# Two convolution layers on eight cores: stages interleaved by tile, grouped convolution one image later

## The chip, the cores and the metric

The kernel runs on the 8 cores of one Trainium2 chip, 4 images of 32 on each; the cores share nothing. The metric is the device time of the slowest core in microseconds. A core has TensorE (PE, the matmul array), VectorE (DVE), ScalarE (ACT), GpSimd (POOL) and SyncE (SP), whose queue issues every DMA. Each engine runs its own list of instructions in order; semaphores are what joins them.

## What is computed

Input x is (32, 512, 48, 48), float32. Both layers normalise over 32 groups of 16 channels first and add a residual.

```python
f = relu(einsum('oc,nchw->nohw', Wc, x) + bc)          # A: 512 -> 128 channels
gk = relu(mean(x) @ Wc.T + bc) * Wkk + bkk             # 3x3 gates from means
sk = relu(einsum(Wc, max over 3x3 cells of x) + bc)    # 3x3 gates from maxima
dynW = relu(einsum(Wck, stack(gk, sk)) + bck)          # 128x128x3x3 kernel per image
y = conv3x3(f, dynW) + b_ad                            # B
x = x + einsum('oc,nchw->nohw', Wf, y) + bf            # C, 128 -> 512; x inside is gn(x)
x = x + grouped_conv3x3(gn(x), kernels, groups=32)     # D
```

## The kernel before

An image is 4 chunks of 128 partitions and 2304 pixels, and 5 tiles (10, 10, 10, 10 and 8 rows; 480 or 384 columns). Float32 accuracy comes from splits: every operand is a high and a low part, and each product is three matmuls (`three`, L1099 to L1101). Stages of an image n on PE:

- A, `a_split`: 5 tiles x 4 chunks x 3 matmuls. ACT makes the high part of x minus the group mean (`x_high`, L529), DVE the low part (`x_low`, L952), through a ring of 5 units. ACT adds the bias and applies relu (`f_whole`, L538), DVE makes the high image (`f_high`, L961), POOL the low image (`f_low`, L465).
- B, `b_tile`: 9 taps x 3 matmuls per tile with kernels that depend on the image (`dyn_kernels`, `dyn_high`, `dyn_low`). ACT and DVE split the result (`y_high` L546, `y_low` L971).
- C, `c_unit`: 20 units of 3 matmuls, chunk by chunk; DVE adds each into x (`residual`, L979), with sums for the statistics; ACT takes squares (`square`, L557).
- D, `d_pair`: 16 pairs of groups per image, 48 matmuls each (L1206); DVE scales and adds (`output`, L991).

In step n PE runs all of A, all of B, and then D pairs of image n-1 between C units of image n. Statistics of image n+1 (`moments` on DVE L782 and, for two chunks, ACT L570 and L575; `maxima` L791) and of the result of C (`x1_means` to `x1_scales`) run beside, joined by small matmuls on PE.

Between C and D a chunk goes through: `normalised` (ACT, L503), `high_half` (ACT, L517, float16 into hl), `low_half` (POOL, L453), `copy_v` (8 DMAs, L349, that shift and shuffle hl into vv), and D. `copy_t` (8 DMAs, L331) copies the chunk into its T slot, from which D's residual comes and where the result is stored from (`store`, L355). x has two slots per chunk, by the parity of the image. `load_x(n+1, c)` (L310) waits until `low_half(n-1, c)` has read its slot. hl is one buffer; chunk 3 uses fl_half in its place. SP's order is written out by hand in `step`; each list of ACT and DVE too. With `kernels` and `kernel_maximum` the grouped weights are scaled and split once, in image 0's step.

## Time and profile before

| | before |
|---|---|
| median of 3 runs | 488.69 us (488.44 to 489.4) |
| profiled execution | 488.56 us |
| its span on the slowest core | 486.8 us |
| spans of the cores | 474.5 to 486.8 us |
| busy: PE, DVE, ACT, POOL | 376.4, 291.4, 230.1, 123.3 us |

The table is read from the top: device time, then the traced core's time from first to last instruction, then how much of it each engine worked. A matmul's length holds its way through the array, so matmuls overlap, and the distance between starts says what one costs. A DMA has an issue on SP and a landing, some microseconds later.

### The profile page before, as it was taken

The numbers are of one execution on the slowest core, as the hardware profiler recorded it, in microseconds if no ns is written. First come the engines' busy times: TensorE is split into PE (matmuls) and PEld (weight loads), VectorE is DVE, ScalarE is ACT, GpSimd is POOL, SyncE is SP. The second block draws the span as 40 slices with busy tenths as digits, with TensorE's granted clock in tenths as the row PEclk, the third lists the DMA queues.
The fourth block names the chain that finished last, engine by engine and source line by source line (L and its number), as shares of the span: only waits on it lengthen the run. The fifth ranks groups of instructions, "written<-read, shape, count | busy, mean of one in ns | idle before, by whom it ended". The sixth has DMA issues, their size and how long they took to land.

```text
span 486.8 us, 9846 instructions; the slowest of 8 cores (474.5 to 486.8 us)
## 1 busy us (share of the span) xinstructions
PE 376.4 (77%) x4208; PEld 296.4 (61%) x4208; DVE 291.4 (60%) x586; ACT 230.1 (47%) x265; POOL 123.3 (25%) x55
## 2 busy tenths in 40 slices
PE   0788998704899999854799999863799999815975
PEld 0644886503578777733668877742668887614854
DVE  5767778965855479836793559846761167502433
ACT  4415700966762268516573269416573265512400
POOL 1032100240533370003143370003143370113510
PEclk9999999955899999978799999978799999957889
DMA  7994000300499529480996509570994024899998
GB/s 220 290 348 172 0 1 0 98 1 1 108 224 222 151 90 266 150 288 4 225 314 154 185 15 266 161 275 13 240 242 107 0 81 124 258 219 309 266 259 300
DMA packets 34591, 80.86 MB, mean 166 GB/s; under 512 B 4881, under 2 KB 21266, under 8 KB 30578
## 3 DMA queue, kind: packets, MB, share of 16 engines
q1 hardware_dynamic: 34546, 80.22, 58.4%
q8 instruction: 33, 0.54, 0.5%
q14 instruction: 12, 0.10, 0.1%
HBM read 21.94 MB, written 18.87 MB: 84 GB/s over the span
## 4 chain that ended last, share of the span: by engine, by line
PE 43%; SPq 21%; DMA 11%; DVE 11%; issue 8%; ACT 6%; POOL 1%; ACTq 0%; DVEq 0%
PE pbd L1206 12%; SPq L349 10%; SPq L331 9%; PE pbd L1099 7%; PE pbd L1101 6%; PE pbd L1100 6%; DVE xs L952 4%; DMA out<-big 3%; DMA big<-x 3%; PE pac L1099 3%; DMA vv<-hl 2%; PE pac L1100 2%; PE pac L1101 2%; DVE mx L791 2%; DMA vv<-fl_half 1%
## 5 line engine op out<-in xcount | busy, mean ns | idle before, releaser
L1206 PE MATMUL pbd<-vv,k_h 64*64 64x288 f16 x1792 | 93.3, 300 | 27.5 <-DMA vv<-fl_half 23.2
L453 POOL TENSOR_TENSOR hl<-big,hl 128x2304 f16<-128x2304 f32 x11 | 48.7, 4429 | 178.0 <-ACT hl L517 178.0
L991 DVE SCALAR_TENSOR_TENSOR big<-pbd,kout,big 128x576 f32<-128x576 f32 x64 | 51.9, 813 | 56.1 <-PE pbd L1206 55.7
L1206 PEld LDWEIGHTS pbd<-vv,k_h 64*64 64x64 f16 x1792 | 50.6, 110 | 42.7 <-DMA vv<-fl_half 24.1
L1099 PE MATMUL pbd<-fh,dynh 128*128 128x480 f32 (+1 forms) x180 | 68.8, 382 | 2.1 <-DVE xs L971 1.2
L1206 PE MATMUL pbd<-vv,k_l 64*64 64x288 f16 x896 | 69.2, 298 | 0.0
L1101 PE MATMUL pbd<-fh,dynl 128*128 128x480 f32 (+1 forms) x180 | 68.8, 382 | 0.0
L952 DVE SCALAR_TENSOR_TENSOR xs<-big,by_chunk,xs 128x480 fp32r<-128x480 f32 (+1 forms) x60 | 58.0, 1007 | 17.9 <-ACT xs L529 17.8
L1100 PE MATMUL pbd<-fl,dynh 128*128 128x480 f32 (+1 forms) x180 | 68.6, 381 | 0.0
L979 DVE SCALAR_TENSOR_TENSOR big<-pac,cols,big 128x480 f32<-128x480 f32 (+1 forms) x80 | 51.2, 696 | 14.6 <-PE pac L1101 14.6
L971 DVE SCALAR_TENSOR_TENSOR xs<-pbd,cols,xs 128x480 fp32r<-128x480 f32 (+1 forms) x20 | 13.9, 697 | 63.6 <-ACT xs L546 63.6
L1099 PE MATMUL pac<-xs,wch 128*128 128x480 f32 (+1 forms) x60 | 27.2, 453 | 30.4 <-issue 24.2
L529 ACT ACTIVATE xs<-big,by_chunk 128x480 fp32r<-128x480 f32 (+1 forms) x60 | 37.5, 672 | 23.5 <-PE pac L1101 23.4
L791 DVE TENSOR_REDUCE mx<-big 128x3 f32<-128x768 f32 x48 | 42.6, 944 | 3.2 <-DMA big<-x 3.2
L546 ACT ACTIVATE xs<-pbd,cols 128x480 fp32r<-128x480 f32 (+1 forms) x20 | 12.7, 641 | 60.8 <-PE pbd L1101 60.8
L1099 PEld LDWEIGHTS pbd<-fh,dynh 128*128 128x128 f32 x180 | 34.0, 189 | 8.7 <-issue 1.6
L1099 PEld LDWEIGHTS pac<-xs,wch 128*128 128x128 f32 x60 | 13.0, 216 | 40.8 <-issue 27.6
L503 ACT ACTIVATE big<-big,b_t,s_t 128x2304 f32<-128x2304 f32 x16 | 36.8, 2300 | 1.5 <-DVE b_t L945 1.4
L1100 PEld LDWEIGHTS pbd<-fl,dynh 128*128 128x128 f32 x180 | 33.9, 189 | 5.8
L1101 PEld LDWEIGHTS pbd<-fh,dynl 128*128 128x128 f32 x180 | 33.9, 188 | 5.7
L1099 PE MATMUL pac<-xs,wfh 128*128 128x480 f32 (+1 forms) x80 | 32.1, 401 | 2.5 <-DVE xs L971 1.3
L465 POOL TENSOR_TENSOR fl<-vv,fh 128x480 fp32r<-128x480 f32 (+1 forms) x20 | 25.4, 1272 | 33.2 <-DVE fh L961 33.2
(159 smaller groups left out, 612.0 us busy)
## 6 DMA issues: line engine op xcount, KB each, us to landing
big<-big SPq DMA_DIRECT2D x128, 144.0 KB, 4.0
big<-x SPq DMA_DIRECT2D x15, 1152.0 KB, 8.5
out<-big SPq DMA_DIRECT2D x15, 1152.0 KB, 7.8
vv<-hl SPq DMA_DIRECT2D x80, 156.5 KB, 3.5
vv<-fl_half SPq DMA_DIRECT2D x32, 156.5 KB, 3.6
big<-kw SPq DMA_DIRECT2D x1, 2048.0 KB, 34.1
fh_half<-hl SPq DMA_DIRECT2D x8, 156.5 KB, 5.4
xs_half<-fl_half SPq DMA_DIRECT2D x8, 156.5 KB, 5.3
```

The costliest lines, as they stand in the source:

```text
L331: sp.dma_start(t_at(n, c)[64 * m + q:64 * m + 64:4, :].rearrange("p (j m) -> p j m", j=GQ), x_at(n, c)[:, lo:lo + HALF_PLANE]).then_inc(t_ ...
L349: sp.dma_start(v_at(n, c)[64 * h + cr:64 * h + 64:4, :, :, :].rearrange("p j s m -> p j (s m)"), hl_at(n, c)[h::2, lo:lo + 2 * WINDOW]).th ...
L453: pool.tensor_tensor(hl_data(n, c, 1), x_at(n, c).rearrange("p (q a w) -> p q a w", q=4, w=HW), hl_data(n, c, 0), ALU.subtract).then_inc(h ...
L529: act.activation(in_planes(xs_at(0, i, m)), x_tile(n, c, t), ACT.Identity, bias=negm[:, c:c + 1]).then_inc(xs_hi, 1)
L791: ins = vec.tensor_reduce(mx[:, c, 3 * band:3 * band + 3], cells[:, :, :, band * CELL:(band + 1) * CELL, :], AX.XYZ, ALU.max)
L952: vec.scalar_tensor_tensor(out=in_planes(xs_at(1, i, m)), in0=x_tile(n, c, t), scalar=negm[:, c:c + 1], in1=in_planes(f32(xs_at(0, i, m))) ...
L979: vec.scalar_tensor_tensor(out=x_tile(n, c, t), in0=in_planes(pac[:, u % C_BANKS, 0:TILES[t][1] * W]), scalar=cols[:, FINAL][:, c:c + 1], ...
L991: vec.scalar_tensor_tensor(out=dst, in0=acc, scalar=kout[:, 2:3], in1=dst, op0=ALU.mult, op1=ALU.add).then_inc(out_done, 1)
L1099: pe.matmul(acc, high_w, high_x, start=start, stop=False)
L1100: pe.matmul(acc, high_w, low_x, start=False, stop=False)
L1101: return pe.matmul(acc, low_w, high_x, start=False, stop=stop)
L1206: ins = pe.matmul(acc, w_[64 * h:64 * h + 64, p, tap, :], v[64 * h:64 * h + 64, j, low, rows, kc:kc + HW], start=tap == 0 and term == 0, s ...
```

## The change

The three stages are no longer run one after the other. A, B and C of an image are interleaved tile by tile, B in thirds (3 taps each), with pairs of D between them, D of image n-1 running from pair 0 to 11 in step n and its pairs 12 to 15 in step n+1. For this:

- A's input is x itself, not x minus the mean: ACT splits it by a copy (`x_high`), POOL subtracts (`x_low`). The mean's share and bc become a row vector `brow`, added by one more matmul per tile. ACT writes the high image straight from PSUM (`f_high`), DVE the low one (`f_low`).
- All moments are on DVE. The squares of the result of C are taken in three parts as tiles come.
- hl serves all four chunks (fl_half only for image 3). T has 3 slots instead of 4, used in turn, and `copy_t` is split in two halves.
- C runs over the four chunks of a tile and shares its 4 banks with D. A has one bank, B two, which the dynamic kernels use too.

Its core, with removed functions left out:

```diff
-        big = sb("big", [P, 12, PX])
+        big = sb("big", [P, 8 + T_SLOTS, PX])
...
-            return big[:, c if n == N - 1 else 8 + c, :]
+            return big[:, c if n == N - 1 else 8 + (Q * n + c) % T_SLOTS, :]
...
+            def copy_t(n, c, m):
+                sp.wait_ge(x1_done, n * CUNITS + ((NT - 2) * Q if m == 0 else CUNITS))
+                if m == 0 and n == 0 and c < T_SLOTS:
...
+                elif m == 0:
+                    before = Q * n + c - T_SLOTS
+                    sp.wait_ge(stored[before % Q], (before // Q + 1) * 16)
+                for q in range(4):
+                    lo = q * PLANE + m * HALF_PLANE
+                    sp.dma_start(t_at(n, c)[64 * m + q:64 * m + 64:4, :].rearrange("p (j m) -> p j m", j=GQ),
+                                 x_at(n, c)[:, lo:lo + HALF_PLANE]).then_inc(t_in[c], 16)
...
+            def x1_out(n):
+                copy_t(n, 0, 1)
+                copy_t(n, 1, 0)
+                copy_t(n, 1, 1)
+                if n >= 1:
+                    store(n - 1, 3)
+                copy_v(n, 0)
+                if n + 2 < N:
+                    load_x(n + 2, 0)
+                copy_t(n, 2, 0)
+                copy_t(n, 2, 1)
             def step(n):
-                copy_v(n - 1, 0)
-                copy_t(n - 1, 1)
-                if n < N - 1:
-                    load_x(n + 1, 0)
-                if n >= 2:
-                    store(n - 2, Q - 1)
-                copy_t(n - 1, 2)
-                copy_t(n - 1, 3)
+                x1_out(n - 1)
+                more = n < N - 1
                 copy_v(n - 1, 1)
-                if n < N - 1:
+                if more:
                     load_x(n + 1, 1)
+                store(n - 1, 0)
+                copy_v(n - 1, 2)
+                copy_t(n - 1, 3, 0)
+                copy_t(n - 1, 3, 1)
+                if more:
                     load_x(n + 1, 2)
+                    store(n - 1, 1)
+                    copy_v(n - 1, 3)
                     load_x(n + 1, 3)
-                    copy_v(n - 1, 2)
-                    store(n - 1, 0)
-                    copy_t(n, 0)
-                    copy_v(n - 1, 3)
-                    store(n - 1, 1)
+                    copy_t(n, 0, 0)
                     store(n - 1, 2)
                 else:
-                    copy_t(n, 0)
-                    copy_v(n - 1, 2)
-                    copy_t(n, 1)
-                    store(n - 1, 0)
-                    copy_t(n, 2)
-                    copy_v(n - 1, 3)
-                    copy_t(n, 3)
-                    store(n - 1, 1)
-                    copy_v(n, 0)
-                    store(n - 1, 2)
-                    copy_v(n, 1)
-                    store(n - 1, 3)
-                    copy_v(n, 2)
-                    copy_v(n, 3)
+                    for c in range(3):
+                        copy_t(n, c, 0)
+            def last():
+                n = N - 1
+                copy_t(n, 0, 1)
+                copy_v(n - 1, 3)
+                copy_t(n, 1, 1)
+                copy_t(n, 2, 1)
+                copy_t(n, 3, 0)
+                copy_t(n, 3, 1)
+                copy_v(n, 0)
+                store(n - 1, 1)
+                copy_v(n, 1)
+                store(n - 1, 2)
+                copy_v(n, 2)
+                store(n - 1, 3)
+                copy_v(n, 3)
+                for c in range(Q - 1):
+                    store(n, c)
+                for p in range(PAIRS - PER_CHUNK, PAIRS):
+                    store_pair(n, p)
...
+            def x_low(n, units):
+                for i in units:
+                    t, c = divmod(i, Q)
+                    m = TILES[t][1] * W
+                    pool.wait_ge(xs_hi, AUNITS * (n - 1) + i + 1)
+                    pool.tensor_tensor(xs_natural(1, n, i), by_plane(x_tile(n, c, t)), f32(xs_natural(0, n, i)),
+                                       ALU.subtract).then_inc(xs_lo, 1)
+                x_low(n, range(XS_RING, 12))
+                low_half(n - 1, 0)
+                x_low(n, range(12, 16))
+                low_half(n - 1, 1)
+                x_low(n, range(16, 20))
+                low_half(n - 1, 2)
+                low_half(n - 1, 3)
+                if n + 1 < N:
+                    x_low(n + 1, range(XS_RING))
...
+            def x_high(n, units):
+                for i in units:
+                    t, c = divmod(i, Q)
+                    k = AUNITS * (n - 1) + i
+                    act.wait_ge(x_in[n % 2][c], (n // 2 + 1) * 16)
+                    if k >= XS_RING:
+                        act.wait_ge(a_mm, k - XS_RING + 1)
+                    act.activation(xs_natural(0, n, i), by_plane(x_tile(n, c, t)), ACT.Copy).then_inc(xs_hi, 1)
+            def f_high(n, t):
+                act.wait_ge(a_mm, AUNITS * (n - 1) + Q * (t + 1))
+                act.activation(by_parity(fh_image, t), pab[:, 0, 0:TILES[t][1] * W].rearrange("p (e a w) -> p e a w", e=2, w=W),
+                               ACT.Relu).then_inc(f_hi, 1)
+            def y_high(n, t):
+                act.wait_ge(b_mm, n * NT + t + 1)
+                reached(act, c_mm, Q * (n * NT + t - 1))
+                act.activation(ys_at(0, n, t).rearrange("p (c m) -> p c m", c=2),
+                               b_bank(n, t)[:, 0:TILES[t][1] * W].rearrange("p (m c) -> p c m", c=2), ACT.Identity,
+                               bias=cols[:, ADD]).then_inc(y_hi, 1)
+            def square(n, c, part):
+                if part == 0:
+                    act.wait_ge(x1_done, n * CUNITS + Q + c + 1)
+                    act.activation(cen[:, c:c + 1], sums[:, c, 0:1], ACT.Copy, scale=-1.0 / MAXW).then_inc(cen_done, 1)
+                    act.wait_ge(cen_done, n * Q + c + 1)
+                elif part == 1:
+                    act.wait_ge(x1_done, n * CUNITS + 3 * Q + c + 1)
                 else:
+                    act.wait_ge(x1_done, n * CUNITS + 4 * Q + c + 1)
+                lo, hi = SQUARED[part].start, SQUARED[part].stop
+                reached(act, sq_done, counted["squares"])
+                act.activation(in_planes(junk[:, 0:4 * (hi - lo)]), in_planes(x_at(n, c))[:, :, lo:hi], ACT.Square,
+                               bias=cen[:, c:c + 1], accum_out=m2[:, c, part:part + 1]).then_inc(sq_done, 1)
...
+            def a_tile(n, t):
...
+                pe.wait_ge(f_lo, n * NT + t)
+                if t == 0:
+                    pe.wait_ge(wc_done, n)
...
+                pe.matmul(acc, brow[0:33, :], ones_col[0:33, :].to_broadcast([33, m]), start=False, stop=True).then_inc(a_mm, 1)
...
+                for c in chunks:
+                    reached(pe, x1_done, n * CUNITS + Q * (t - 1) + c + 1)
+                    reached(pe, out_done, issued["d"] - (1 if c < 2 else 0))
...
+            def dyn_kernels(n, at):
...
+                if at == 2:
+                    pe.wait_ge(dyn_done, 3 * n + 2)
```

The lists of the other engines after the change, written short (image and tile in brackets; "n+1" items only if there is such an image, D of n-2 only from n = 2 on):

```
PE, image 0: as before up to A; B0; then per tile t: B t part 0, C t-1, B t parts 1, 2;
  at t = 4: group_mean(1) ahead of part 2, group_variance(1) after it, C4 chunk 0, kernel_inputs(1), C4 rest
PE, step n: A0, dyn 0, dyn 1, D12, x1 mean, D13, dyn 2, x1 variance, A1, D14, D15 (all D of n-2), B0.0, B0.1,
  A2, B0.2, B1.0, C0, B1.1, D0, D1 (of n-1), A3, B1.2, D2, D3, B2.0, C1, B2.1, A4, B2.2, D4, D5, B3.0, C2, B3.1,
  D6, D7, B3.2, D8, D9, B4.0, C3, B4.1, group_mean, B4.2, group_variance, D10, D11, C4 chunk 0, kernel_inputs, C4 rest
ACT, image 0: ..., y_high 0, 1, x_high(1, 0..4), y_high 2, kernels(0), square part 0 x4, y_high 3, kernels(1), y_high 4,
  root_first, square 0, 1 part 1, gate_rows, square 2, 3 part 1
ACT, step n: x_high 5, 6, square(n-1) 0, 1 part 2, f_high 0, square(n-1) 2, 3 part 2, dyn_high 0, 1, x_high 7, 8,
  root_second, x_high 9, normalised 0, dyn_high 2, f_high 1, x_high 10, 11, high_half 0, normalised 1, f_high 2,
  x_high 12, 13, y_high 0, x_high 14, 15, high_half 1, normalised 2, f_high 3, y_high 1, x_high 16..19, high_half 2,
  square part 0 x4, f_high 4, y_high 2, normalised 3, high_half 3, y_high 3, x_high(n+1, 0..4), square 0, 1 part 1,
  y_high 4, root_first(n+1), square 2 part 1, gate_rows(n+1), square 3 part 1
DVE, image 0: ..., moments(1,0), y_low 0, moments(1,1), residual 0, kernel_maximum, y_low 1, residual 1, moments(1,2),
  y_low 2, maxima(1,0), residual 2, kernel_scales, maxima(1,1), y_low 3, moments(1,3), maxima(1,2), residual 3,
  maxima(1,3), means and variances of 1, y_low 4, scaled(1), residual 4 chunk 0, gate_low, bias_low, residual 4 rest
DVE, step n: x1_means, f_low 0, output 12, x1_group_means, dyn_low 0, 1, output 13, x1_variances, x1_scales, f_low 1,
  dyn_low 2, output 14, 15 (of n-2), f_low 2, y_low 0, residual 0, moments(n+1,0), output 0, 1 (of n-1), f_low 3,
  maxima(n+1,0), y_low 1, output 2, 3, residual 1, moments(n+1,1), f_low 4, y_low 2, maxima(n+1,1), output 4, 5,
  residual 2, moments(n+1,2), output 6, 7, y_low 3, maxima(n+1,2), moments(n+1,3), output 8, 9, residual 3,
  maxima(n+1,3), means and variances of n+1, y_low 4, scaled(n+1), output 10, 11, residual 4 chunk 0, gate_low,
  bias_low, residual 4 rest
In step 3 PE and DVE run D0 to D3 of image 2 only; D4 to D15 of image 2 and D of image 3 follow after C.
```

## Rows read from the trace of the kernel before

**Rows 1.** The page: head, part 1, one line each of parts 5 and 6

```profile
span 486.8 us, 9846 instructions; the slowest of 8 cores (474.5 to 486.8 us)
...
PE 376.4 (77%) x4208; PEld 296.4 (61%) x4208; DVE 291.4 (60%) x586; ACT 230.1 (47%) x265; POOL 123.3 (25%) x55
...
L952 DVE SCALAR_TENSOR_TENSOR xs<-big,by_chunk,xs 128x480 fp32r<-128x480 f32 (+1 forms) x60 | 58.0, 1007 | 17.9 <-ACT xs L529 17.8
...
big<-x SPq DMA_DIRECT2D x15, 1152.0 KB, 8.5
```

**Rows 2.** Stages (us): length, busy PE, PEld, DVE, ACT, POOL; clock, DMA share, GB/s

```profile
47.50:119.70 72.20, 48.93 (x217) 39.18 (x217) 55.02 (x117) 37.89 (x47) 11.29 (x6) 0.85 0.06 17
119.70:234.00 114.30, 92.72 (x1044) 72.60 (x1045) 75.30 (x146) 60.47 (x71) 33.06 (x11) 0.92 0.61 166
234.00:343.00 109.00, 91.30 (x1044) 72.54 (x1044) 71.98 (x146) 57.88 (x69) 28.91 (x12) 0.92 0.62 178
```

**Rows 3.** Order of time, PE inside B: start, length, what

```profile
48.34 0.39 PE L1099 MATMUL pbd<-fh,dynh 128*128 128x480 f32 x1
48.56 0.39 PE L1100 MATMUL pbd<-fl,dynh 128*128 128x480 f32 x1
```

**Rows 4.** Order of time, DVE in the tail: outputs of back-to-back D pairs

```profile
442.82 0.82 DVE L991 SCALAR_TENSOR_TENSOR big<-pbd,kout,big 128x576 f32<-128x576 f32 x1 [0.71 <-PE pbd L1206]
444.35 0.82 DVE L991 SCALAR_TENSOR_TENSOR big<-pbd,kout,big 128x576 f32<-128x576 f32 x1 [0.71 <-PE pbd L1206]
```

**Rows 5.** Stages around the end of image 1's step

```profile
222.00:234.00 12.00, 1.98 (x50) 1.33 (x50) 7.99 (x9) 5.16 (x8) 4.43 (x1) 0.76 0.21 59
234.00:237.00 3.00, 2.99 (x8) 2.54 (x9) 1.22 (x2) 0.91 (x2) 0.00 (x0) 0.50 1.03 212
```

**Rows 6.** Order of time, SP's queue: start, length, issues

```profile
261.09 5.03 SPq L349 DMA_DIRECT2D vv<-hl  x8
...
437.60 6.96 SPq L349 DMA_DIRECT2D fh_half<-hl  x8
...
464.74 5.03 SPq L349 DMA_DIRECT2D vv<-fl_half  x8
```

**Rows 7.** Order of time, POOL

```profile
47.04 1.14 POOL L465 TENSOR_TENSOR fl<-vv,fh 128x480 fp32r<-128x480 f32 x1 [0.34 <-DVE fh L961]
...
101.07 4.06 POOL L448 TENSOR_TENSOR k_l<-big,k_h 128x2048 f16<-128x2048 f32 x1 [2.18 <-ACT k_h L625]
...
240.35 1.56 POOL L465 TENSOR_TENSOR fl<-vv,fh 128x480 fp32r<-128x480 f32 x1
...
256.63 4.43 POOL L453 TENSOR_TENSOR hl<-big,hl 128x2304 f16<-128x2304 f32 x1 [3.00 <-ACT hl L517]
271.49 4.44 POOL L453 TENSOR_TENSOR hl<-big,hl 128x2304 f16<-128x2304 f32 x1 [10.43 <-ACT hl L517]
```

**Rows 8.** Order of time, ACT: the high_half that waited for the landing

```profile
269.28 2.13 ACT L517 ACTIVATE hl<-big 128x2304 f16<-128x2304 f32 x1 [2.51 <-DMA vv<-hl]
```

**Rows 9.** Groups by line and shape: count, busy us, mean ns, idle before

```profile
L979 DVE SCALAR_TENSOR_TENSOR big<-pac,cols,big 128x480 f32<-128x480 f32 x64 | 43.0, 718 | 14.6 <-PE pac L1101 14.6
L791 DVE TENSOR_REDUCE mx<-big 128x3 f32<-128x768 f32 x48 | 42.6, 944 | 3.2 <-DMA big<-x 3.2
...
L557 ACT ACTIVATE fh<-big,by_chunk 128x2304 fp32r<-128x2304 f32 x12 | 26.8, 2230 | 0.5 <-ACT by_chunk L553 0.2
...
L782 DVE BATCH_NORM_STATS2 bst<-big 128x6 f32<-128x384 f32 x48 | 22.8, 546 | 6.3 <-DMA big<-x 6.3
...
L754 DVE TENSOR_REDUCE kout<-big 128x1 f32<-128x4096 f32 x1 | 4.4, 4410 | 0.0
```

**Rows 10.** DMA issues of one step, 218 to 335: KB each, us to landing

```profile
big<-x SPq DMA_DIRECT2D x4, 1152.0 KB, 5.6
```

**Rows 11.** Order of time, DVE around image 0's statistics

```profile
99.59 0.16 DVE L911 TENSOR_TENSOR vb<-vb 128x4 f32<-128x4 f32 x1
101.11 4.03 DVE L913 TENSOR_TENSOR vb<-by_chunk 128x4 f32<-128x4 f32 x1 [1.36 <-ACT by_chunk L553]
```

859 lines of the change are left out of this document (462 added, 397 removed).

## The prediction

> **What bounds the kernel now.** I read the page's head first: the cores span 474.5 to 486.8 us, the profile is of the slowest, and TensorE is busy 77% of it, VectorE 60%; no engine is full [rows 1]. Then the same core cut at the program's milestones: the head up to the first B matmul (47.5 us), image 0's B and C up to image 1's first A matmul (72.2), the steps of images 1 and 2 (114.3 and 109.0, starts at 119.7 and 234.0) and, from 343.0, image 3 with the tail (143.8) [rows 2]. In the step of 109.0 TensorE is busy 91.3. Its matmuls follow each other at 0.227 us (B, 480 columns) [rows 3] and a D pair at 1.53 [rows 4]. So a step's array work at full clock is at most 0.227 x (108 + 0.8 x 27) = 29.4 for B, 13.1 each for A and C (60 matmuls), 16 x 1.53 = 24.5 for D: 80 us. The change aims at the 29 between 80 and 109: the idle gap at a step's end (PE busy 1.98 of 12), the half clock right after it [rows 5], A paced by ACT and DVE, and D waiting for transfers.
>
> Second question: what else limits a step if the array's order no longer does? The chain of chunks. A chunk of image n-1 goes normalised, high_half, low_half, copy_v, landing; only low_half frees the x slot that load_x(n+1, c) writes, and with one hl buffer the next high_half waits for the landing of the V copy before it. The trace shows one round undelayed: low_half ends at 261.06, copy_v issues from 261.09 to 266.12, the next high_half starts at 269.28, its low_half ends at 275.93. A round is 14.9 us [rows 6 to 8].
>
> **The changes with one answer.** x_low leaves DVE: 58.0 us in three images [rows 1], 19.3 per step. ACT loses four moment passes per image, each like a square's 2.23, and DVE gains their bn_stats, 12 x 0.546 = 6.6 [rows 9]. DVE falls from 72 per step [rows 2] to about 61, ACT from 58 to about 51. POOL gains 20 x_low, which the trace lacks there; the nearest row is f_low on the same size, 1.14 undisturbed and 1.56 beside DVE [rows 7]. I take 1.14, 23 us per step, bounds 18 (low_half's 4.43 for 2304 elements, by size) and 31, hidden in POOL's idle time (28.9 busy of 109 [rows 2]). If POOL falls behind ACT, each A tile waits for its four units' lag. The bias as a row product: five matmuls of 0.23 per image, between 0 and 1 us. None of this lies on the path found below; I cost it at nothing.
>
> **Head.** The third dyn product now shares a bank with the second and waits for its DVE evacuation, behind two casts and a POOL f_low: +1.8, first B matmul at 49.4.
>
> **Image 0.** ACT has y_high(0,3) behind kernels(0) (two passes over 2048 elements, 2.0 each by the square's 2.23 for 2304) and the four first parts of squares. kernels(0) waits for kernel_scales, which DVE reaches only after moments, three residuals (43.0 for 64 units) and the kernel maximum of 4.41 [rows 9]. Adding in DVE's order from y_low(0,0) at 57.0: moments 22.8/8 = 2.85, residual 4 x 0.65, maximum 4.4 give 66.8; y_low, residual (c_tile 1 ends 70.1), moments give 73.9; y_low 2 at 75.7, maxima 42.6/16 = 2.65, residual (c_tile 2 ends 78.9), scales: 81.6. ACT: + 4.0 + 4 x 1.45 (a 960-element part: an estimate, 960/2304 of the 2.23, and 0.5 for fixed costs and its small copy) + 0.6 = 91.9. DVE: y_low 92.6, moments, maxima, residual, maxima (2.85 + 3 x 2.6) 103.3, group statistics 2.6, the last part of B with y_high and y_low 3.3, scaled 2.7, gates and the rest of C 3.5: A(1) starts at 115.5, against 119.7. In between the array idles 8 us twice.
>
> **Steps 1 and 2.** Times t from the first A matmul. The last residual ends at t = 2.3. ACT's second part of square 3 (and 2, in step 1) is still queued after the gates, then x_high 5 and 6, then the four third parts: 6 to 8. From 8: variance on DVE with one wait for POOL 1.4, matmul 0.6, root 0.3, six dependent scales 1.4 to 2, and 0.4 for an x_high ahead of normalised: 12.5, with 1 us for hops (+1.5 in step 2 for outputs 12 and 13; that step lacks one late square, so I take the same). normalised 2.3, dyn_high, f_high and two x_high 2.6, high_half 2.1, low_half 4.4: chunk 0 ends at 24. Two rounds of 14.9: chunk 2 ends at 53.8. Now **three T slots** matter: copy_t of chunk 3 needs the slot of chunk 0, so it stands in SP's queue behind copy_v of chunk 2. 5.0 for issuing each [rows 6], 4 to land: normalised(3) can begin at 68, and with 2.3 + 2.1 + 4.4 low_half(3) ends at 77. copy_v 5, load_x 0.6, landing 6.5 (between the 5.6 of a steady step and the 8.5 of the whole run [rows 1, 10]): the last chunk of image n+1 is there at t = 89. DVE stands in its queue at moments(n+1, 3), and behind it wait outputs 8 and 9, through them c_tile(3) (the banks are shared with D), residual(3), the last maxima, group_mean, which PE waits for ahead of the last part of B, and group_variance. After the landing: moments 2.85, output 0.8, c_tile and residual 3.8; 2 more because the array was idle for some 12 us and restarts at half clock [rows 5]; maxima 2.6, statistics 3, B's part with y and root 3, scaled 2.7, outputs and the first C unit 1.6, kernel inputs 1.5, C 2.6: 26.5. Step = 89 + 26.5 = 115.5, against 114.3 and 109.0. What the interleaving gains in the array is idle time waiting for this load. Image 2 starts at 231, image 3 at 346.5.
>
> **Image 3 and tail.** No loads. ACT's y_high(3,3) stands behind normalised(3), which waits for the T copy (t = 68): c_tile(3) at 74, C ends at 86. Statistics 6.5, then normalised, high, low: 101. SP has 28 issues queued ahead of copy_v(3,0), copy_v(2,3) among them: 28 x 0.63 = 18, 104 [rows 6]. V issue and landing 8.2: D(3,0) at 112. The other three chunks are paced by hl and issue as before, where the first V issue ended at 444.6 and the fourth at 469.8 [rows 6], 25.2 later: last V at 137, four pairs and output 7, store 3.5: 147.5, against 143.8.
>
> **Sum.** 49.4 + 66.1 + 115.5 + 115.5 + 147.5 = 494.0 of span, against 486.8. The profiled execution lasted 488.56, 1.8 more than its span, and the median is 488.69, 0.1 from it. Forecast 495.8.
>
> **Rivals.**
> *A, the load isn't what ends last (faster).* For: each wait in my chain is one that the trace has only partly; x_high, y_high and f_high could run ahead, the gap of 12 us would shrink, and transfers land earlier. Against: the round of 14.9 is measured, the SP order is fixed. With load 3 landed at 76 to 78, as with a T copy that doesn't delay it, a step is 103, the array restarts warm, and image 3 gains 4 of its wait for T: 494.0 - 2 x 12.5 - 4 = 465 of span, 466.8 us. Chance 0.34.
> *B, the port of DVE and POOL (slower).* In the trace a 4-element tensor_tensor of DVE takes 4.03 us while POOL's subtraction of k_l runs from 101.07 to 105.13, and ends with it, against 0.16 elsewhere [rows 7, 11]. The Trainium skill, "SBUF — State Buffer", section "Who interferes with whom", says that a DVE instruction with two SBUF inputs and a GpSimd one that reads SBUF exclude each other for the whole instruction; the trace agrees. The x1 statistics (some 10 such operations) now lie beside the five x_low at t = 2 to 12, and those of scaled beside x_low(n+1). I have 1 us for this in the 12.5. If each of 10 waits for most of an x_low (1.14), a step gets 8 longer, decided from the point where POOL has one ready at each link: 3 x 8 more, 518 of span, 519.8 us. Chance 0.12.
> *C, it cancels (same).* The chain is there but 2 us shorter per round than worked out in a step or two: 487 of span, 488.7 us. Chance 0.09.
> My forecast, 489 to 507 us, has 0.45.
>
> **How the numbers follow.** Faster than -0.2%: A and a sliver of the forecast's own spread, 0.36; same (within 0.2%, about what a measurement tells from no change) 0.08; slower 0.56. The range takes in the middle of A and most of B: 465 to 517.
>
> **What would show it.** Right: image 1's A starts near 115; DVE idle for 5 to 12 us ahead of moments(n+1, 3) with big<-x as releaser; PE idle at t = 78 to 90 in steps 1 and 2 with the clock halved after it; steps of 112 to 119; the T copy of chunk 3 issued after the third V copy. Wrong: steps near 100 with PE busy over 85%, or POOL x_low of over 1.5 us with A waiting for it, or small DVE operations of 1 us and more at every link (B). The number most in doubt is t = 12.5 to 24, the chain's start: each us there moves the sum by three.

## The result, and the profile after

Four runs of the changed kernel take 503.3 to 506.1 us, median 504.0, against 489.0 before: a ratio of 1.0315 (95% interval 1.0281 to 1.035). It is slower. The forecast was 495.8. In some executions one half of the chip shows a lower clock and the time is some per cent longer; the medians and ratios here and below are those of the other runs.

The page of the changed kernel, its head, part 1, and from part 5 the groups whose idle time grew or went (columns as in [rows 1]):

```profile
span 502.9 us, 10155 instructions; the slowest of 8 cores (494.1 to 502.9 us)
...
PE 388.4 (77%) x4223; PEld 311.7 (62%) x4223; DVE 261.0 (52%) x597; ACT 207.4 (41%) x302; POOL 163.9 (33%) x94
...
L467 POOL TENSOR_TENSOR xs<-big,xs 128x480 fp32r<-128x480 f32 (+1 forms) x60 | 69.9, 1194 | 131.9 <-ACT xs L528 131.9
...
L1166 PE MATMUL pcd<-xs,wfh 128*128 128x480 f32 (+1 forms) x80 | 35.4, 442 | 52.7 <-DVE big L1006 36.3
```

Against [rows 1] VectorE has 30 us less to do and ScalarE 23, GpSimd 41 more; x_low costs 1.19 us on GpSimd. C's first matmuls waited 36.3 us for VectorE's outputs (L1006). The order of time in the step of image 1 shows where that is. SyncE first (start, length, issues), then VectorE, then TensorE:

```profile
171.38 5.03 SPq L330 DMA_DIRECT2D vv<-hl  x8
176.52 6.12 SPq L305 DMA_DIRECT2D big<-big  x8
182.68 0.60 SPq L287 DMA_DIRECT2D big<-x  x1
192.35 0.35 SPq L336 DMA_DIRECT2D out<-big  x1
194.25 5.75 SPq L330 DMA_DIRECT2D vv<-hl  x8
200.05 0.58 SPq L287 DMA_DIRECT2D big<-x  x1
...
207.83 2.86 DVE L796 BATCH_NORM_STATS2 bst<-big 128x6 f32<-128x384 f32 x6 [11.95 <-DMA big<-x]
...
211.56 0.74 PE L1166 MATMUL pcd<-xs,wfh 128*128 128x480 f32 x1 [14.68 <-DVE big L1006]
```

V copy of chunk 2, T copy of chunk 3 behind it, V copy of chunk 3, then the load of image 2's chunk 3. VectorE stands 12 us at moments(2, 3) until it lands at 207.8, and TensorE 14.7 us behind outputs 8 and 9 and their banks. The step began at 116.9, so the landing is at t = 90.9 (forecast 89).

The table cuts every core's span at the same milestones (first B matmul, first A matmul of images 1, 2 and 3, C's last matmul, end) and gives the median over the eight cores. The forecast's terms stand for the slowest core.

| us | head | image 0 | step 1 | step 2 | image 3 to C's end | C's end to the end | span |
|---|---|---|---|---|---|---|---|
| before | 46.1 | 72.1 | 112.7 | 108.8 | 67.1 | 76.8 | 483.1 |
| after | 47.5 | 66.3 | 114.8 | 113.8 | 83.8 | 70.7 | 498.3 |
| after, profiled core | 49.3 | 67.6 | 114.8 | 113.6 | 84.0 | 73.7 | 502.9 |
| forecast | 49.4 | 66.1 | 115.5 | 115.5 | 86 | 61.5 | 494.0 |

The loss is in image 3 (+16.7 up to C's end, -6.1 after it) and in the steps (+2.1, +5.0); image 0 gained 5.8. The tail of the profiled core, SyncE and then TensorE:

```profile
432.53 7.27 SPq L330 DMA_DIRECT2D xs_half<-hl  x8
439.85 12.35 SPq L305 DMA_DIRECT2D big<-big  x16
452.30 5.03 SPq L330 DMA_DIRECT2D fh_half<-fl_half  x8
...
460.64 0.70 PE L1285 MATMUL pcd<-fh_half,k_h 64*64 64x288 f16 x8 [11.41 <-DMA fh_half<-fl_half]
...
473.93 0.44 PE L1285 MATMUL pcd<-vv,k_h 64*64 64x288 f16 x5 [1.51 <-issue]
...
481.25 0.32 PE L1285 MATMUL pcd<-vv,k_l 64*64 64x288 f16 x3 [2.30 <-issue]
...
493.34 0.44 PE L1285 MATMUL pcd<-xs_half,k_l 64*64 64x288 f16 x1 [2.41 <-issue]
```

The 24 issues from 432.53 to 452.20 take 0.82 us each, where I had 0.63. And TensorE stops inside D pairs, "issue" being named, which is no wait that the profile shows; there are four such stops here, 7.3 us in all (the third, of 1.13 us, ends at 486.65).

### The profile page after: what moved, and what is told of

It is laid out like the page before. It is cut to its first block, busy times and chain, and to the rows that moved or that the text cites. A ratio compares the mean times of both kernels' runs of the same rounds, so it can differ in the third digit from the quotient of the medians.

```text
span 502.9 us, 10155 instructions; the slowest of 8 cores (494.1 to 502.9 us)
## 1 busy us (share of the span) xinstructions
PE 388.4 (77%) x4223; PEld 311.7 (62%) x4223; DVE 261.0 (52%) x597; ACT 207.4 (41%) x302; POOL 163.9 (33%) x94
## 4 chain that ended last, share of the span: by engine, by line
PE 32%; DVE 16%; SPq 15%; DMA 13%; ACT 10%; POOL 7%; issue 5%; ACTq 0%
SPq L330 9%; DMA big<-x 6%; PE pcd L1285 6%; PE pab L1166 5%; POOL hl L450 5%; SPq L305 5%; PE pab L1168 5%; PE pab L1167 5%; DMA big<-big 4%; DVE big L994 3%; DVE mx L805 3%; PE pcd L1166 2%; PE pcd L1195 2%; ACT hl L517 2%; DVE bst L796 2%
## 5 line engine op out<-in xcount | busy, mean ns | idle before, releaser
L467 POOL TENSOR_TENSOR xs<-big,xs 128x480 fp32r<-128x480 f32 (+1 forms) x60 | 69.9, 1194 | 131.9 <-ACT xs L528 131.9
L1285 PE MATMUL pcd<-vv,k_h 64*64 64x288 f16 x1664 | 81.9, 288 | 3.4 <-issue 2.6
L1006 DVE SCALAR_TENSOR_TENSOR big<-pcd,kout,big 128x576 f32<-128x576 f32 x64 | 50.9, 813 | 50.0 <-PE pcd L1285 49.9
L1166 PE MATMUL pcd<-xs,wfh 128*128 128x480 f32 (+1 forms) x80 | 35.4, 442 | 52.7 <-DVE big L1006 36.3
L1166 PE MATMUL pab<-fh,dynh 128*128 128x480 f32 (+1 forms) x180 | 73.1, 406 | 2.0 <-DVE dynl L906 2.0
L1168 PE MATMUL pab<-fh,dynl 128*128 128x480 f32 (+1 forms) x180 | 70.5, 392 | 0.0
L1167 PE MATMUL pab<-fl,dynh 128*128 128x480 f32 (+1 forms) x180 | 70.3, 391 | 0.0
L1285 PE MATMUL pcd<-vv,k_l 64*64 64x288 f16 x832 | 64.4, 287 | 2.3 <-issue 2.3
L994 DVE SCALAR_TENSOR_TENSOR big<-pcd,cols,big 128x480 f32<-128x480 f32 (+1 forms) x80 | 52.3, 696 | 18.7 <-PE pcd L1168 18.5
L1285 PEld LDWEIGHTS pcd<-vv,k_h 64*64 64x64 f16 x1664 | 49.0, 106 | 13.6 <-issue 8.7
L1166 PEld LDWEIGHTS pcd<-xs,wfh 128*128 128x128 f32 x80 | 17.6, 220 | 59.2 <-issue 35.5
L564 ACT ACTIVATE junk<-big,by_chunk 128x960 f16<-128x960 f32 (+1 forms) x48 | 44.8, 933 | 15.1 <-DVE big L994 13.0
```

What stands on the lines that cost most here:

```text
L467: pool.tensor_tensor(xs_natural(1, n, i), by_plane(x_tile(n, c, t)), f32(xs_natural(0, n, i)), ALU.subtract).then_inc(xs_lo, 1)
L564: act.activation(in_planes(junk[:, 0:4 * (hi - lo)]), in_planes(x_at(n, c))[:, :, lo:hi], ACT.Square, bias=cen[:, c:c + 1], accum_out=m2[: ...
L994: vec.scalar_tensor_tensor(out=x_tile(n, c, t), in0=in_planes(pcd[:, c, 0:TILES[t][1] * W]), scalar=cols[:, FINAL][:, c:c + 1], in1=x_tile ...
L1006: vec.scalar_tensor_tensor(out=dst, in0=acc, scalar=kout[:, 2:3], in1=dst, op0=ALU.mult, op1=ALU.add).then_inc(out_done, 1)
L1166: pe.matmul(acc, high_w, high_x, start=start, stop=False)
L1167: pe.matmul(acc, high_w, low_x, start=False, stop=False)
```

## The experiments

Each was run three rounds or more, beside the kernel before on the same chip (its medians there: 489.1 to 491.5). The milestones, medians over the cores of one profiled execution each; k5 and k6 have the same steps and differ by 4.5 us in step 1, so a difference of less than that in a single step says little by itself. The five executions that leave the changed kernel's steps alone (after, e3, e5, k2, t1) have 114.8 to 117.4 and 113.7 to 115.3. The last column is the median of a kernel's runs, and a profiled execution can lie off it (e1's took 492.3):

| us | image 0 | step 1 | step 2 | image 3 to C's end | C's end to the end | span | time, median |
|---|---|---|---|---|---|---|---|
| after | 66.3 | 114.8 | 113.8 | 83.8 | 70.7 | 498.3 | 504.0 |
| e1 moments late | 66.1 | 108.6 | 108.3 | 83.8 | 71.0 | 487.2 | 497.3 |
| e2 no T copy 3 | 67.1 | 112.6 | 109.3 | 76.1 | 70.8 | 485.4 | 493.1 |
| e6 load first | 66.7 | 111.8 | 109.2 | 83.8 | 69.5 | 489.9 | 498.6 |
| e7 y first | 67.0 | 120.2 | 119.4 | 77.0 | 71.4 | 502.0 | 509.3 |
| e4 on before | 72.1 | 121.4 | 120.9 | 85.4 | 79.0 | 525.9 | 533.6 |
| e3 V copy ahead | 67.6 | 117.4 | 115.3 | 83.8 | 70.8 | 500.4 | 505.0 |
| e5 no stores | 67.4 | 115.5 | 115.0 | 83.7 | 67.4 | 496.1 | 501.1 |
| k2 T on ScalarE | 67.6 | 115.6 | 113.7 | 83.8 | 67.8 | 495.5 | 503.1 |
| t1 both | 67.4 | 115.8 | 114.0 | 84.0 | 66.7 | 495.6 | 503.1 |
| e8 six edits | 65.4 | 108.6 | 108.6 | 77.6 | 74.5 | 483.6 | 489.2 |
| k1 five edits | 65.3 | 106.0 | 104.6 | 76.5 | 71.7 | 472.4 | 479.2 |
| k3 x1 statistics too | 65.4 | 110.6 | 109.2 | 77.8 | 70.4 | 481.6 | 488.0 |
| k5 C ahead | 65.4 | 102.5 | 105.6 | 79.0 | 70.4 | 472.0 | 479.7 |
| k6 k5, T on ScalarE | 66.2 | 107.0 | 107.3 | 78.9 | 68.2 | 476.8 | 483.0 |

### What ends a step: e1, e2, e6, e7

**e1.** VectorE, in step(n):

```diff
                     maxima(n + 1, 2)
-                    moments(n + 1, 3)
                     output(n - 1, 8)
                     output(n - 1, 9)
                 residual(n, 3)
                 if more:
+                    moments(n + 1, 3)
                     maxima(n + 1, 3)
```

> The changed kernel with one edit: the moments of the next image's chunk 3 stand behind residual(n, 3) in VectorE's queue, so outputs 8 and 9, C's tile 3 and its residuals no longer wait for the chunk's load. Theory (the load of chunk 3 is what ends a step's free time; everything behind it in VectorE's queue is on the path): two outputs of 0.82 and about 3.8 of C and residuals leave the path, 5 us less in each of the steps of images 1 and 2, 494 us against 504. Rival (the array's own order or ScalarE paces the step, the wait for the load is only the last of several): under 1 us per step, 502 to 504 us. In neither case does the time from image 3's first A matmul to the end (157.6) move.

Measured: 6.2 and 5.5 us less in the two steps, nothing elsewhere; 497.3 us, 7 less than the changed kernel, where the theory had 10. The array now waits in another place:

```profile
206.72 2.86 DVE L796 BATCH_NORM_STATS2 bst<-big 128x6 f32<-128x384 f32 x6 [7.66 <-DMA big<-x]
...
213.01 0.59 PE L1295 MATMUL ps<-mv,ind 128*128 128x4 f32 x2 [13.06 <-DVE mv L851]
```

Both outputs and C's tile 3 were done when the load landed; what is left is the load itself. The load is the last wait, as forecast.

**e6.** SyncE, in step(n):

```diff
                     store(n - 1, 1)
-                    copy_v(n - 1, 3)
                     load_x(n + 1, 3)
+                    copy_v(n - 1, 3)
```

> The changed kernel with one edit in SyncE's steps: load(n+1, 3) is issued ahead of the V copy of chunk 3 instead of behind it (both wait for the same low_half). Theory (this load is what the steps of images 1 and 2 wait for): its issue comes 5.8 us earlier, its landing 4 to 6 (it now shares the engines with the V copy), each of the two steps loses 4 to 6 us, 493 to 496 against 504; image 0 and the tail don't move. Rival (the load competes with the V copy and lands little earlier, or the step is held by another wait right behind it): under 2 us per step, 500 to 504.

Measured: 3.0 and 4.6 us less in the steps, 498.6 us, between the theory (4 to 6 each) and the rival. On core 0 the load is issued at t = 75.6 instead of 83.2 and is there at 83.9 instead of 90.9:

```profile
193.12 0.33 SPq L287 DMA_DIRECT2D big<-x  x1
193.55 6.56 SPq L330 DMA_DIRECT2D vv<-hl  x8
...
201.44 2.86 DVE L796 BATCH_NORM_STATS2 bst<-big 128x6 f32<-128x384 f32 x6 [6.28 <-DMA big<-x]
```

VectorE's idle time falls from 11.95 to 6.28 us, and core 0's step by 5.5; in the median less reaches the step's end.

**e7.** ScalarE, in step(n):

```diff
+                y_high(n, 3)
                 normalised(n - 1, 3)
                 high_half(n - 1, 3)
-                y_high(n, 3)
```

> The changed kernel with one edit in ScalarE's steps: y_high(n, 3) stands ahead of normalised(n-1, 3) and high_half(n-1, 3) instead of behind them. Theory (two waits in a row: ScalarE's for the T copy of chunk 3 delays C's tile 3 in every step, but in the steps of images 1 and 2 the load of x lands later and hides that, in image 3 nothing hides it): steps 1 and 2 within 1 us, image 3's stretch from its first A matmul to C's end 84 to 76 us, and what follows it unchanged, 496 us. Rival 1 (the gain in image 3 is given back in the tail, where SyncE has the V copy of image 2's chunk 3 and the T copies): 502 to 504. Rival 2 (C's tile 3 also sets the steps): 5 us less in each of them too, 486.

Measured: image 3 up to C's end 77.0 against 83.8, as the theory had it; but the steps grew by 5.4 and 5.6 us, on all eight cores, and the whole is slower, 509.3. No theory had that. ScalarE (core 0, whose step 1 began at 117.3), then SyncE:

```profile
190.79 0.66 ACT L548 ACTIVATE xs<-pab,cols 128x480 fp32r<-128x480 f32 x1 [14.83 <-PE pab L1168]
191.35 2.30 ACT L504 ACTIVATE big<-big,b_t,s_t 128x2304 f32<-128x2304 f32 x1
193.68 2.14 ACT L517 ACTIVATE hl<-big 128x2304 f16<-128x2304 f32 x1
...
205.41 0.58 SPq L287 DMA_DIRECT2D big<-x  x1
```

normalised(0, 3) now stands behind a y_high that waits 14.8 us for B's tile 3; by the changed kernel's t of 68.4 it could have begun at 185.7. The load goes out at t = 88.1 instead of 83.2, and the step is longer by about that. So of a wait put ahead of a link of the chunk's chain the part counts that outlasts the link's own readiness, here 5.7 us of 14.8, and TensorE pays it at the step's end, several engines away from where it was put.

**e2.** SyncE, in copy_t (`scrap` is a new tile), and chunk 3 issued with chunk 2 in x1_out; VectorE waits for store 0 ahead of output 12:

```diff
+                if n < N - 1 and c == 3:
+                    for q in range(4):
+                        sp.dma_start(scrap[:, 32 * m + 8 * q:32 * m + 8 * q + 8], cols_in).then_inc(t_in[c], 16)
+                    return
```

> The changed kernel without the T copies of chunk 3 of images 0 to 2 (eight transfers of 4 KB into an unused tile stand in their place, issued with the other T copies, so chunk 3's residual is wrong); the same three T slots. Theory (with three slots the T copy of chunk 3 waits behind the V copy of chunk 2 and holds normalised(3), and through it low_half(3), the V copy and load(n+1, 3)): low_half(3) ends some 8 us earlier, the load lands at t = 82 instead of 91, the steps of images 1 and 2 lose 7 to 9 us each, and image 3 some 4 of its wait for T: 484 to 488 us against 504. Rival 1 (the array's order bounds the step): 502 to 504. Rival 2 (the V copy of chunk 3 is held by something else, the array's D pairs or the hl buffer): the wait moves to there and the steps lose under 3 us each, 498 to 504.

Measured: 2.2 and 4.5 us in the steps, where I expected 7 to 9, and 7.7 in image 3, where I expected 4. ScalarE in step 1 (begun at 117.6):

```profile
176.37 2.30 ACT L509 ACTIVATE big<-big,b_t,s_t 128x2304 f32<-128x2304 f32 x1
182.80 2.14 ACT L522 ACTIVATE hl<-big 128x2304 f16<-128x2304 f32 x1 [4.14 <-DMA vv<-hl]
```

normalised(0, 3) runs at t = 58.8, 9.6 us earlier than in the changed kernel, but high_half(0, 3) waits for the V copy of chunk 2 to leave the one hl buffer: the wait that rival 2 named, while the time, 493.1, lies between it and the theory. The slot's price in a step is about half of what I gave it or less, because the buffer's round stands right behind it. The run also leaves out the transfers of these T copies, and how much of the gain is theirs isn't separated.

### The chain in the kernel before: e4

```diff
                     gate_rows(n + 1)
-                    normalised(n, 0)
+                    for i in range(2, XS_RING):
+                        x_high(n + 1, i)
                     dyn_high(n + 1)
+                    normalised(n, 0)
                     high_half(n, 0)
-                    for i in range(2, XS_RING):
-                        x_high(n + 1, i)
...
-                if n:
-                    low_half(n - 1, 0)
                 for t in range(NT):
                     f_low(n, t)
+                if n:
+                    low_half(n - 1, 0)
```

> The kernel before with two edits and none of the change's others: ScalarE makes the high halves of units 2 to 4 of the next A and the dyn kernels ahead of normalised(0) and high_half(0), and GpSimd makes low_half(0) behind the f_lows instead of ahead of them. In its trace the array stands idle from 222 to 234 until the dyn kernels' low part is done, which waits behind an x_low that a low_half of GpSimd blocks. Theory (this gap is the array's main loss and can be closed without interleaving): steps 2 and 3 lose 6 to 9 us each, image 1's some 3, about 470 us against 489, faster than both kernels. Rival (the chunk chain, normalised, high_half, low_half, V copy, load, paces this kernel too; delaying its first link by 5 to 8 us moves every load and D pair by as much): 486 to 493 us.

Measured: 533.6 us, 9% slower than before (ratio 1.0899, 1.0854 to 1.0945); both theories were far off, the rival in size alone. Step 2 on core 0: low_half of chunk 0 on GpSimd, then ScalarE, then TensorE in B:

```profile
261.45 4.43 POOL L453 TENSOR_TENSOR hl<-big,hl 128x2304 f16<-128x2304 f32 x1
...
279.50 2.31 ACT L503 ACTIVATE big<-big,b_t,s_t 128x2304 f32<-128x2304 f32 x1 [19.42 <-DMA big<-big]
...
289.53 0.74 PE L1099 MATMUL pbd<-fh,dynh 128*128 128x480 f32 x1 [17.80 <-DVE xs L971]
```

It starts 17.6 us behind the step's first A matmul (243.82); in the kernel before it starts 8.5 us ahead of it:

```profile
225.50 4.43 POOL L453 TENSOR_TENSOR hl<-big,hl 128x2304 f16<-128x2304 f32 x1 [43.16 <-ACT hl L517]
```

The V copy of chunk 0 goes out behind this low_half, and the T copy of chunk 1 behind that V copy; ScalarE stands 19.4 us at normalised(1) until the T copy lands, and y_high and B stand behind it: 17.8 us of idle array, and 18 us more in image 3. The gap itself did close (the array waits 2.4 us ahead of image 2's A), so the idle gap of [rows 5] was the price of an early start of the chain, and cheap. The edit delays the chain by 26 us, far more than the gap's length; an order that shortens the gap without that delay wasn't tried.

### The tail: e3, e5, k2, t1

**e3.** SyncE, in last():

```diff
                 copy_t(n, 2, 1)
+                copy_v(n, 0)
                 copy_t(n, 3, 0)
                 copy_t(n, 3, 1)
-                copy_v(n, 0)
```

> The changed kernel with one edit in SyncE's tail: the V copy of image 3's chunk 0 is issued ahead of the eight T copies of chunk 3 instead of behind them. Theory (the queue of T copies is what the first V copy of the tail waits for: its issue began at 452.3 where its low half was ready at about 445): 8 issues of 0.63 us, 5 us, leave the path, all four V issues and the D pairs move with it, the stretch from C's end to the last D goes from a median of 64.8 us over the cores to 60, 499 us. Rival (the following chunks are paced by normalised, high_half and low_half, and by transfers in crowds): only the first pairs come earlier, under 1.5 us are left at the end, 502.5 to 504.

Measured: 70.8 us from C's end to the end, as after; 505.0. SyncE on core 1:

```profile
439.76 5.70 SPq L305 DMA_DIRECT2D big<-big  x8
445.99 5.52 SPq L330 DMA_DIRECT2D fh_half<-fl_half  x8
451.61 4.94 SPq L305 DMA_DIRECT2D big<-big  x8
456.60 1.22 SPq L336 DMA_DIRECT2D out<-big  x1
457.91 7.38 SPq L330 DMA_DIRECT2D vv<-hl  x8
```

The first V copy comes 6 us earlier, the second at 457.9, where core 1 of the changed kernel has it at 457.4, the same issues in another order:

```profile
457.43 7.04 SPq L330 DMA_DIRECT2D vv<-hl  x8
```
The rival is right on the time, not on the reason: it is SyncE's own queue, in which no pause is longer than 0.6 us up to the end of the third V issue.

**e5.** The same function, without `store(n - 1, 1)`, `store(n - 1, 2)` and `store(n - 1, 3)`, the last waits lowered by one store each.

> The changed kernel without the stores of image 2's chunks 1 to 3 (3 of its 19 output transfers, 3.5 MB, which the changed kernel issues between the V copies of image 3; those outputs are missing). Theory (the tail's 10 us over my forecast are the transfers' crowd: V issues of 6 to 7.4 us instead of 5, gaps of the array in the middle of a D pair in which nothing that the profile shows was waited for, and the half clock after one of 4 us): the last V issue ends 2 to 3 us earlier, the gaps inside the pairs of image 3 shrink from 7.4 us to under 2, the span loses 6 to 9 us, 495 to 498 against 504. Rival (the D pairs are held by the chain normalised, high_half, low_half, issue, whatever the transfers do; the gaps have another cause): 502 to 504 with the gaps as they are.

Measured: 3.3 us less after C's end, 501.1 us; the stops inside D pairs fall from 4.5 us (mean over the cores, 2.1 to 7.3) to 2.3, and there is one per core instead of two to four. That is half of the theory's 6 to 9 us, and with the time, 501.1, the run lies between theory and rival.

**k2.** SyncE's `copy_t(n, 3, 0)` and `copy_t(n, 3, 1)` leave last(); ScalarE has the same eight transfers:

```diff
                 for c in range(Q):
                     normalised(n, c)
                     high_half(n, c)
+                    if c == 0:
+                        copy_t_last()
```

> The changed kernel with one edit in the tail: image 3's eight T copies of chunk 3 are issued by ScalarE, behind high_half(3, 0), where it stands idle for 5.6 us, instead of by SyncE ahead of the first V copy. Theory (from C's end on SyncE's queue of 56 issues is what paces the tail: in the run with the first V copy moved ahead, the first D pair came 6 us earlier and the second V copy not at all, since SyncE is never idle from 433 to 472 us): first V issue 5 us earlier, second 2 to 3, last 3; the stretch from C's end to the last D 62 against 64.8, 501 us. Rival A (ScalarE pays for each issue and delays normalised of chunk 1): 503 to 506. Rival B (the transfers themselves are the bound, DMA share 1.05): V issues stretch to 7 us and the end doesn't move.

Measured: 2.9 us less after C's end (67.8 against 70.7), as the theory had it. The time, 503.1 (ratio to the kernel before 1.0252, 1.0156 to 1.0348), is the changed kernel's within the intervals; the profiled spans show it, and so does k6 against k5, where the order was already changed, with 2.2.

**t1** takes k2 and e5 together.

> The changed kernel with two cuts in the tail at once: the eight T copies of chunk 3 of image 3 are issued by ScalarE behind high_half(3, 0), and the stores of image 2's chunks 1 to 3 are left out (those outputs are missing). Each alone took 2.5 us from the stretch between C's end and the last D (median over the cores 64.8 to 62.3 and 62.4). Theory (two separate shares of the tail's excess over my forecast of 57 us: SyncE's queue of issues, each dearer while transfers crowd, and the array's stops every 128 matmuls for its instructions, which wait behind the transfers): the two add up, 59 to 60 us, with one stop of the array left; 497 to 499 us in all. Rival (both take away the same wait): 62, 501 us.

Measured: 66.7 us from C's end to the end, 1.1 less than k2 alone: the two don't add up. Up to the last D pair (to the start of its last row of matmuls, some 0.6 us before its end) it is 62.5 in the median, and the time is 503.1, both the rival's, but the cores fall into two sets. Three (1 to 3) have no stop of TensorE and need 57.3 to 58.7, close to the forecast (57 to the pair's end); five have one of 3 us and need 62.5 to 62.9. Core 0, the stop and the stages around it (us, busy by engine, granted clock, DMA share):

```profile
486.63 0.45 PE L1292 MATMUL pcd<-xs_half,k_l 64*64 64x288 f16 x1 [3.05 <-issue]
...
483.00:486.60 3.60, 0.58 (x19) 0.25 (x11) 0.69 (x1) 0.00 (x0) 0.00 (x0) 0.99 1.00 340
486.60:489.60 3.00, 2.97 (x52) 2.19 (x56) 0.82 (x1) 0.00 (x0) 0.00 (x0) 0.50 0.84 292
```

The stop costs 3 us and the half clock after it, 1.2 instead of 2.4 GHz, 1.5 more (half of the second row's 3.0). The cores without a stop then wait longer for their last stores, 7.2 to 8.6 us against 3.9 to 4.5, so that all eight end within 1.3 us of each other (65.9 to 67.2). Behind the array stand the transfers.

### Versions: e8, k1, k3, k5, k6

**e8** joins e1, e6, e7 and e3 with `y_high(0, 3)` ahead of `kernels(0)` and the squares in image 0, and moves image 2's stores behind the V copies of chunks 2 and 3.

> The changed kernel with six edits of order together: moments(n+1, 3) behind residual(n, 3) (as in the run of that edit alone, 6 us less per step), load(n+1, 3) ahead of the V copy of chunk 3, y_high(n, 3) ahead of normalised(n-1, 3), y_high(0, 3) ahead of the two passes over the kernels and the four squares in image 0, image 3's first V copy ahead of the T copies of chunk 3, and the stores of image 2 behind the third and fourth V copy of image 3. Theory (each wait is on the path by itself): image 0 7 us less, the steps of images 1 and 2 10 to 11 each, image 3 8 up to C's end, the rest 6: 460 to 464 against 504 and 489. Rival (behind the removed waits stands the round of the single hl buffer, 15 to 16 us per chunk, and the work of the array at 80 us per step plus the half clock): half of it is left, 475 to 482.

Measured: 489.2 us, ratio to the kernel before 0.9944, slower than both theory and rival. The steps stay at 108.6, e7's harm in them; the late stores cost 3 to 4 us at the end (74.5 against 70.7, and 71.7 in k1).

**k1** is e8 with the stores back in their places and e7's edit in image 3 alone:

```diff
+                if not more:
+                    y_high(n, 3)
                 normalised(n - 1, 3)
                 high_half(n - 1, 3)
+                if more:
+                    y_high(n, 3)
```

> The changed kernel with five edits of order: moments(n+1, 3) behind residual(n, 3); load(n+1, 3) ahead of the V copy of chunk 3; y_high(n, 3) ahead of normalised(n-1, 3) in image 3's step alone (in the combined run before it stood so in every step); y_high(0, 3) ahead of the kernels' passes in image 0; image 3's first V copy ahead of the T copies of chunk 3. Theory (in the run of y_high first the steps of images 1 and 2 grew by 5.5 us, because normalised(n-1, 3), high_half and low_half, and so the load, stood behind a wait for B's tile 3; the same 5 us were in the combined run's 108.6): steps of 103 to 105 us, image 3's 77 up to C's end, 467 to 470 us in all. Rival (108.6 is set by something else, the single hl buffer's round or the array): steps stay at 107 to 109, 474 to 479.

Measured: steps of 106.0 and 104.6, near the theory's 103 to 105; 479.2 us, faster than the kernel before (ratio 0.9767, 0.9657 to 0.9876; whether by more than 2% is left open), but some 10 us above the theory's sum and at the upper end of the rival's.

**k3** moves B's tile 4, C's tile 4, D pairs 10 to 15, the x1 statistics and normalised(n, 0) ahead of the next A.

> The changed kernel with the end of each step of images 1 and 2 put in another order on all engines: B's tile 4, D pairs 10 and 11 and C's tile 4 no longer stand behind the statistics of the next image's chunk 3, but ahead of them, where the array waits 13 us for the load; so the residuals, the statistics of x1, normalised(n, 0), high_half and low_half of chunk 0 come ahead of image n+1's first A matmul; D pairs 12 to 15 fill the waits of the statistics; besides load(n+1, 3) ahead of the V copy, y_high(0, 3) early in image 0 and image 3's first V copy early. Theory (the step is the chain from one load's landing to the next: 24 us of statistics and C, 12.5 to the chain's start, rounds of 15 to 16, load): C off the chain gives 5 us, the chain's start comes some 15 us earlier from the second step on: step 1 100 us, step 2 88 to 92, image 3 up to C's end 70 to 77, the rest as before: 440 to 455 us in all. Rival (the array's own work, 80 us at full clock, and the waits of A and B inside the step, for ScalarE and VectorE, are now the bound): steps of 98 to 102, 460 to 468. Rival 2 (the D pairs put ahead of the statistics wait for V copies that land later than now): slower, 480 and more.

Measured: 110.6 and 109.2, far from 88 to 92, and 488.0 us. The time is rival 2's (480 and more), but its reason isn't in the trace: in step 2 of core 0 TensorE has no wait of over 0.7 us for a V copy. It has none of over 0.7 us at all from 243 to 320 us, which is rival 1's picture, the array's own work, though with longer steps than its 98 to 102. In this step SyncE has

```profile
276.38 5.54 SPq L330 DMA_DIRECT2D vv<-hl  x8
282.01 5.06 SPq L305 DMA_DIRECT2D big<-big  x8
```

with the third V copy at t = 49, hardly earlier than the changed kernel's 54.5 although the first one went out 18 us earlier relative to A: high_half(1, 2) stands behind a y_high in ScalarE's queue and the T slot waits for outputs 0 to 3. At the step's end the x1 statistics wait for squares, and the next image's for them. A part of the chain started early is held at the next place where its order is tied to the array's.

**k5** moves B's tile 4, D pairs 10 and 11, C's tile 4 and the squares alone; **k6** adds k2's edit.

> The five edits of order of the run k1, and in the steps of images 1 and 2 B's tile 4, D pairs 10 and 11, C's tile 4 and the late squares ahead of the next image's moments of chunk 3, which wait for the load; the statistics of x1 stay in the next step. Theory (from the load's landing to the next A only moments, maxima, group statistics, scaled and the kernel inputs are left, some 13 us instead of 18): steps of 99 to 101 us against 105 to 106, 468 to 471 us in all. Rival (the array's own work ends at t = 85, as in the run with the x1 statistics moved too, and the load no longer counts): 102 to 105, 474 to 479.

> The kernel of k5 with the eight T copies of chunk 3 of image 3 issued by ScalarE behind high_half(3, 0). Theory: 2.5 us less than k5 from C's end to the last D. Rival (with the first V copy already ahead of these T copies SyncE's queue is no longer what the V copies wait for): the same as k5 within 1 us.

Measured: 479.7 (0.9793, 0.971 to 0.9876) and 483.0 us (0.9769, 0.9672 to 0.9866), the same as k1 within the intervals. k5's steps are 102.5 and 105.6. In step 1 on core 0 VectorE takes up moments(2, 3) at 205.6 without a wait for the load, straight from the residuals of C's tile 4: the load is off the path and the array's and VectorE's own work is on it, as the rival has it. In k6 the tail is 2.2 us shorter than in k5, as its theory has it, and the time isn't. All of k1, k5 and k6 beat both kernels.

## Why the prediction was right or wrong

**Right.** The head came to 49.3 (49.4; over the cores 45.6 to 49.3), image 0 to 67.6 (66.1) with y_high(0, 3) done at 92.7 (91.9), the steps to 114.8 and 113.6 (115.5 each), the landing to t = 90.9 (89), C's end in image 3 to 84.0 (86). The steps' part of the mechanism holds: that the load of chunk 3 ends a step is shown by e1 and e6, that the chain before it sets the load by e7. VectorE's and ScalarE's idle rows were where they were forecast. Rival A didn't come about: no step is near 103 without an edit. Rival B neither: beside x_low only single small operations of VectorE take about 1 us, and steps would have had to be 8 longer.

**Right in place, wrong in size.** The working gives the third T slot 8 us of the chain (t = 68 to 77 for chunk 3, where a T copy that doesn't delay would have given 103 for the step). e2, which also leaves out the copies' transfers, gives it 2 to 4.5 per step: the hl buffer's round is nearly as late. In image 3 it is 7.7, not the 4 that I had in rival A.

**The step that failed: image 3 and the tail, 147.5 us, measured 157.6.** Its 10.1 us are the whole miss of the span but for terms that cancel (494.0 against 502.9). By its parts, on the profiled core: up to C's end 2 less than forecast. The path was right, and two of its terms were too small.

The first is "28 x 0.63 = 18" and the V issue behind it: from C's end (429.2) to D(3, 0) at 460.6 it took 31.4 us where I had 112 - 86 = 26. The 28 issues themselves took 22.2 (429.96 to 452.20). [rows 6] has one row of eight issues at 6.96 us, 0.87 each, beside those of 5.03, and I took the price of the 5.03 for all. Nor is it that every issue is dearer in a crowd. Of the 28, 24 took about 0.6 us, and four took 1.15 to 2.06. The first of these four, a stretch of 20 issues some 30 us earlier with none of them, and the windows of both stretches (columns as in [rows 2]), where the DMA share is 1.08 in the cheap one and 0.62 in the dear one:

```profile
432.53 1.71 SPq L330 DMA_DIRECT2D xs_half<-hl  x1
...
402.35 12.90 SPq L305 DMA_DIRECT2D big<-big  x20
...
402.40:415.20 12.80, 9.21 (x43) 7.67 (x42) 2.96 (x9) 3.58 (x2) 0.00 (x0) 0.99 1.08 203
432.50:439.80 7.30, 7.30 (x226) 6.44 (x222) 4.74 (x13) 3.62 (x3) 0.00 (x0) 1.00 0.62 174
```

The second term is the array behind the V copies. From D(3, 0) to the end of the last D pair it took 38.4 us where I had 31. "The other three chunks are paced by hl and issue as before" held: the fourth V issue ended 24.8 us after the first (25.2), and its last transfer landed at 486.7, 26.1 after the first's. Four pairs behind that would end at 492.8 (an estimate, 4 x 1.53 [rows 4]); the last one ended at 499.1. The array had lost 7.3 us in four stops, of which the first is hidden, since behind it the array still waits 0.44 us for the V copy of chunk 2, and it ran at half clock for 3.4 us after the last one (granted 0.51 from 493.30 to 496.70, 1.00 behind the other three). [rows 6] was all that I had looked at for the tail of the kernel before, and not TensorE's own gaps there; four of its cores have such stops of about 1 us and more too, up to 2.7.

t1 shows the stops' share: where no stop falls, the stretch to the last D is 57 to 59. What e5, k2 and t1 together don't give back is some 5 us of 70.7 against my 61.5; V copies, T copies and the stores of image 3 remain and weren't taken away; where these 5 come from is open.

## What to carry to other kernels

When the order on the bounding engine is loosened, write down the chain that frees the next tile's buffer and price it to its landing; that time, and not the engine's idle gaps, is the new step. A wait put ahead of a link of that chain, on whatever engine, costs as much as it outlasts what the link waits for anyway (e7, e4), so the cheapest cure is to move links ahead of waits and the consumers of a late load behind everything that doesn't need it (e1, k1). For a tail full of issues take their price from all the rows that you have, the dear ones too, and look at the busy engine's unexplained stops.
